# A recurrent LSTM and spiking kernel: one activation for gates i and g, one wait at h, one copy of h, and another order of loads and seeds

### What does this kernel compute?

```python
def step(carry, xw_t):                      # the LSTM; xw_t is x @ Wx + b
    prev_h, prev_c = carry
    a = xw_t + prev_h @ Wh
    i = jax.nn.sigmoid(a[:, :Hdim])
    f = jax.nn.sigmoid(a[:, Hdim:2 * Hdim])
    o = jax.nn.sigmoid(a[:, 2 * Hdim:3 * Hdim])
    g = jnp.tanh(a[:, 3 * Hdim:])
    next_c = f * prev_c + i * g
    next_h = o * jnp.tanh(next_c)
    return ((next_h, next_c), next_h)
...
def step(carry, wx_t):                      # the spiking layer; wx_t is x @ W.T
    ut, st = carry
    ut = a * (ut - st) + (1.0 - a) * (wx_t + st @ Vz)
    st = spike_boxcar(ut - THRESHOLD)
    return ((ut, st), st)
...
x = x + _L0_cond_ref(x, cond_1024, L0_cond_Wx, L0_cond_Wh, L0_cond_b)
x = x + _L1_cond_ref(x, L1_cond_W, L1_cond_V, L1_cond_alpha, cond_1024, cond_1024)
```

### What does the change do?

- Gate g's bank and the bank that holds the turned i become one two-bank tile, and one activation with scale 0.25 takes the tanh of both. The g columns of both weight matrices and g's bias are doubled at the start, so that the same scale fits.
- The two factors of the scan lie in one tile, where that activation writes them with one access pattern.
- The tanh of o and the tanh of c count up one semaphore, and the multiplication that makes h waits once.
- h of a chunk's last step is written once, into the last slot, which the next chunk's first step reads; before, it was also written into slot 0.
- VectorE's waits for the matmuls and seeds behind its turns of wy, g and o stand ahead of the forget part instead of behind the scan.
- The small inputs come in one transfer, the order of the first loads and of GpSimd's preparations differs, the first seeds are made without bias matmuls (VectorE adds the bias), and there are 25 warm-up matmuls where there were 14.

```diff
-WARM_UPS, WARM_SEEDS, WARM_COLS = 14, 4, 512
+WARM_UPS, WARM_SEEDS, WARM_COLS = 25, 4, 512
...
-        scan_mul = sb("scan_mul", [128, KB, 3])
-        scan_add = sb("scan_add", [128, KB, 3])
+        scan_in = sb("scan_in", [128, 2, HALVES + 1, BATCH, 3])
+        scan_line = scan_in[:, :, :, :, :].rearrange("p n k b s -> p (n k b s)")
+        add_line, mul_line = (scan_line[:, lo:lo + 3 * KB] for lo in (1, 3 * (KB + BATCH)))
+        scan_add, scan_mul = (a.rearrange("p (m s) -> p m s", s=3) for a in (add_line, mul_line))
+        ig_tanh = scan_in[:, :, 0:HALVES, :, 2]
...
-        unit_ps = bank("unit_ps")
+        pair_ps = ctx.enter_context(nc.psum_tensor("pair_ps", [128, 2, 512], F32))
+        unit_ps, g_bank = pair_ps[:, 0], pair_ps[:, 1]
+        ig_ps = pair_ps[:, :, 0:HB].rearrange("p n (k r) -> p n k r", r=C)
...
+        def last_h(s):
+            return s if s else STEPS
...
             dve.wait_ge(i_summed, t + 1)
-            nc.vector.transpose(it_ps, i_ps[:, 0:HB]).then_inc(it_ready, 1)
+            nc.vector.transpose(it_ps, i_ps[:, 0:HB]).then_inc(ig_parts, 1)
...
+            if spiking and s == 1:
+                dve.wait_ge(wy_summed, t0)
+            if s == 2:
+                dve.wait_ge(g_multiplied, t0 + STEPS)
+                dve.wait_ge(g_set, t0)
+            if s == 3:
+                dve.wait_ge(o_multiplied, t0 + STEPS)
+                dve.wait_ge(o_set, t0)
             dve.wait_ge(forget_parts, 2 * (t + 1))
             nc.vector.scalar_tensor_tensor(out=scan_add[:, :, 2], in0=tf[:, :], scalar=1.0, in1=c_half[:, :],
                                            op0=ALU.add, op1=ALU.mult).then_inc(scan_parts, 1)
-            dve.wait_ge(scan_parts, 3 * (t + 1))
+            dve.wait_ge(scan_parts, 2 * (t + 1))
...
             if s == 2:
-                dve.wait_ge(g_multiplied, t0 + STEPS)
-                dve.wait_ge(g_set, t0)
                 turn(g_next[:, :, :], gi_ps).then_inc(g_turned, STEPS)
...
-            dve.wait_ge(o_ready, t + 1)
-            dve.wait_ge(tanh_ready, t + 1)
-            nc.vector.scalar_tensor_tensor(out=h_of((s + 1) % STEPS), in0=gate_o, scalar=1.0,
-                                           in1=by_half(c_tanh), op0=ALU.add, op1=ALU.mult).then_inc(h_ready, 1)
-            if s == STEPS - 1:
-                nc.vector.scalar_tensor_tensor(out=h_of(STEPS), in0=gate_o, scalar=1.0,
-                                               in1=by_half(c_tanh), op0=ALU.add,
-                                               op1=ALU.mult).then_inc(h_kept, STEPS)
+            dve.wait_ge(h_parts, 2 * (t + 1))
+            nc.vector.scalar_tensor_tensor(out=h_of(s + 1), in0=gate_o, scalar=1.0, in1=by_half(c_tanh),
+                                           op0=ALU.add, op1=ALU.mult).then_inc(h_ready, 1)
...
-                act.wait_ge(it_ready, t + 1)
-                nc.scalar.activation(by_half(scan_add[:, :, 1]), batch_rows(it_ps),
-                                     ACT.Tanh, scale=0.25).then_inc(scan_parts, 1)
-                act.wait_ge(g_summed, t + 1)
-                nc.scalar.activation(by_half(scan_mul[:, :, 2]), g_ps[:, :, lo:hi],
-                                     ACT.Tanh, scale=0.5).then_inc(scan_parts, 1)
+                act.wait_ge(ig_parts, 2 * (t + 1))
+                nc.scalar.activation(ig_tanh, ig_ps[:, :, :, lo:hi], ACT.Tanh, scale=0.25).then_inc(scan_parts, 1)
                 act.wait_ge(o_summed, t + 1)
                 nc.scalar.activation(by_half(to[:, :]), o_ps[:, :, lo:hi],
-                                     ACT.Tanh, scale=0.25).then_inc(o_ready, 1)
+                                     ACT.Tanh, scale=0.25).then_inc(h_parts, 1)
                 act.wait_ge(c_ready, t + 1)
-                nc.scalar.activation(c_tanh, scan[:, :, 2], ACT.Tanh, scale=0.5).then_inc(tanh_ready, 1)
+                nc.scalar.activation(c_tanh, scan[:, :, 2], ACT.Tanh, scale=0.5).then_inc(h_parts, 1)
...
         def pool_chunk(pool, ending, more, t0, stored=None):
-            pool.wait_ge(h_kept, t0)
+            pool.wait_ge(h_ready, t0 + 1)
...
-            pe.wait_ge(ones_ready, 1)
-            pe.wait_ge(bias_doubled, 3)
             pe.wait_ge(first_in, 16)
             pe_first_seeds(pe)
```

More of the change, by code:

```diff
@@ L42, with build @@
 WIDE = PAD + BATCH + PAD
-def build(nc, x, cond, wx, wh, bias, bias_lines, bias_units, wt, v, eye, noteye, alpha_row, alpha_unit, out):
+BIAS_FI, BIAS_GO, COND, ALPHA = 0, 2 * HB, 2 * HB + 2 * HALVES, 2 * HB + 2 * HALVES + KB
+SMALL = ALPHA + HALVES
+def build(nc, x, small, wx, wh, wt, v, eye, noteye, alpha_row, out):
     with ExitStack() as ctx:
@@ L66, in build @@
         noteye_sb = sb("noteye_sb", [128, HALVES, HID])
-        bias_row = sb("bias_row", [1, ZW])
+        small_sb = sb("small_sb", [128, SMALL])
         bias_fi = sb("bias_fi", [128, 2, HB])
         bias_go = sb("bias_go", [128, 2, HALVES])
-        ones = sb("ones", [1, ROWS])
+        raw_fi = small_sb[:, BIAS_FI:BIAS_GO].rearrange("p (n c) -> p n c", n=2)
+        raw_go = small_sb[:, BIAS_GO:COND].rearrange("p (n k) -> p n k", n=2)
+        cond_sb, a_raw = small_sb[:, COND:ALPHA], small_sb[:, ALPHA:SMALL]
         idle_bf = sb("idle_bf", [128, WARM_COLS], BF16)
@@ L74, in build @@
         oma_row = sb("oma_row", [128, HID])
-        a_raw = sb("a_raw", [128, HALVES])
         a_unit = sb("a_unit", [128, KB])
-        cond_sb = sb("cond_sb", [128, KB])
         x_load = sb("x_load", [128, HALVES, ROWS])
@@ L107, in build @@
         out_unit = sb("out_unit", [128, HALVES, ROWS])
-        f_ps, i_ps, o_bank, g_bank = bank("f_ps"), bank("i_ps"), bank("o_ps"), bank("g_ps")
-        unit_ps = bank("unit_ps")
+        f_ps, i_ps, o_bank = bank("f_ps"), bank("i_ps"), bank("o_ps")
+        pair_ps = ctx.enter_context(nc.psum_tensor("pair_ps", [128, 2, 512], F32))
+        unit_ps, g_bank = pair_ps[:, 0], pair_ps[:, 1]
         it_ps, c_tanh = unit_ps[:, 0:HB], unit_ps[:, 2 * HB:2 * HB + KB]
+        ig_ps = pair_ps[:, :, 0:HB].rearrange("p n (k r) -> p n k r", r=C)
         scan_flat = unit_ps[:, HB:HB + 3 * KB]
         scan = scan_flat.rearrange("p (m s) -> p m s", s=3)
-        g_ps, o_ps = (b[:, 0:HALVES * ROWS].rearrange("p (k r) -> p k r", r=ROWS) for b in (g_bank, o_bank))
+        g_ps, o_ps = (b[:, 0:HALVES * C].rearrange("p (k r) -> p k r", r=C)[:, :, 0:ROWS] for b in (g_bank, o_bank))
         rec_ps = bank("rec_ps")
@@ L135, in build @@
         wh_in = sem("wh_in")
-        cond_in = sem("cond_in")
-        bias_in = sem("bias_in")
-        weights_in = sem("weights_in")
+        small_in = sem("small_in")
+        alpha_in = sem("alpha_in")
+        eye_in = sem("eye_in")
+        v_in = sem("v_in")
+        wt_in = sem("wt_in")
         idle_ready = sem("idle_ready")
-        ones_ready = sem("ones_ready")
         bias_doubled = sem("bias_doubled")
         table_ready = sem("table_ready")
+        g_doubled = sem("g_doubled")
         setup = sem("setup")
@@ L151, in build @@
         first_seeded = sem("first_seeded")
+        first_set = sem("first_set")
         g_multiplied = sem("g_multiplied")
@@ L169, in build @@
         i_summed = sem("i_summed")
-        g_summed = sem("g_summed")
         o_summed = sem("o_summed")
         ft_ready = sem("ft_ready")
-        it_ready = sem("it_ready")
-        o_ready = sem("o_ready")
+        ig_parts = sem("ig_parts")
         forget_parts = sem("forget_parts")
@@ L177, in build @@
         c_ready = sem("c_ready")
-        tanh_ready = sem("tanh_ready")
+        h_parts = sem("h_parts")
         h_ready = sem("h_ready")
-        h_kept = sem("h_kept")
         y_ready = sem("y_ready")
@@ L202, in product, with product_unit @@
             return last
-        def product_unit(ps, right, w, gate, cols):
+        def product_unit(ps, right, w, gate, cols, start=False):
             for m in range(HALVES):
@@ L209, in product_unit @@
                         last = nc.tensor.matmul(ps[C * j:C * (j + 1), m, cols], w[:, k, lo:lo + C], right(k),
-                                                start=False, stop=k == HALVES - 1, skip_group_check=True)
+                                                start=start and m == 0 and k == 0, stop=k == HALVES - 1,
+                                                skip_group_check=True)
             return last
@@ L215, in pe_first_seeds @@
             pe.wait_ge(x_doubled, STEPS)
[L216 to L229, removed]
+            product(f_ps, ROWS, lambda k: x_seed[:, k, :], wx_sb, True, F).then_inc(first_seeded, 1)
+            product(i_ps, ROWS, lambda k: x_seed[:, k, :], wx_sb, True, I).then_inc(first_seeded, 1)
+            product_unit(o_ps, lambda k: x_seed[:, k, :], wx_sb, O, slice(0, ROWS), True).then_inc(first_seeded, 1)
+            pe.wait_ge(g_doubled, 1)
+            product_unit(g_ps, lambda k: x_seed[:, k, :], wx_sb, G, slice(0, ROWS), True).then_inc(first_seeded, 1)
         def pe_x(ps, gate, halves=range(HALVES)):
```

(118 more changed lines are left out.)

### What did one profiled run look like?

The page is one execution under the profiler, slowest core; times in us unless marked ns, Lnnn a source line. Parts: engine busy times, 40 slices in busy tenths (PEclk is TensorE's granted clock), DMA queues, the critical chain, the costliest instruction groups (busy, mean ns, idle before and its releaser), DMA issues. The chain is left out here.

```text
span 2105.0 us, 311959 instructions
## 1 busy us (share of the span) xinstructions
PE 1880.0 (89%) x135610; PEld 1640.4 (78%) x135610; DVE 1668.1 (79%) x10258; ACT 1037.0 (49%) x6659; POOL 958.2 (46%) x4368
## 2 busy tenths in 40 slices
PE   6998898989898998989898989989898989899987
PEld 5777777777777777777777777778777777777776
DVE  2888788888888888888888888888888878788887
ACT  2555454545454544545454545454454545454554
POOL 2444444444444444444444444444444444444444
PEclk7999999999999999999999999999999999999999
DMA  2000000000000000000000000000000000000000
GB/s 67 3 3 2 3 2 3 2 3 2 3 3 3 3 3 3 3 3 3 3 2 3 2 3 2 3 3 3 2 3 3 3 3 3 3 2 3 2 3 3
DMA packets 75597, 8.80 MB, mean 4 GB/s; under 512 B 74433, under 2 KB 74689, under 8 KB 75202
## 3 DMA queue, kind: packets, MB, share of 16 engines
q1 hardware_dynamic: 74880, 7.51, 2.6%
q10 hardware_dynamic: 578, 0.08, 0.0%
HBM read 5.46 MB, written 2.10 MB: 4 GB/s over the span
## 5 line engine op out<-in xcount | busy, mean ns | idle before, releaser
L199 PE MATMUL f_ps<-wh_sb,h_pad 128*8 128x64 f32 x16384 | 421.8, 220 | 147.3 <-DVE h_pad L350 133.8
L403 ACT ACTIVATE tf<-ft 128x4 f32<-128x4 f32 x1024 | 210.7, 206 | 608.5 <-DVE ft L321 608.5
L209 PE MATMUL o_ps<-h_pad,wh_sb 128*32 128x2 f32 x32768 | 484.3, 174 | 7.4 <-issue 7.4
L199 PE MATMUL rec_ps<-v_sb,spikes 128*2 128x64 f32 x16400 | 463.2, 219 | 5.2 <-DVE spikes L314 4.0
L209 PE MATMUL g_ps<-h_pad,wh_sb 128*32 128x2 f32 x32768 | 466.3, 172 | 1.0 <-issue 1.0
L199 PEld LDWEIGHTS f_ps<-wh_sb,h_pad 128*8 128x8 f32 x16384 | 245.0, 89 | 262.0 <-DVE h_pad L350 241.0
L209 PEld LDWEIGHTS g_ps<-h_pad,wh_sb 128*32 128x32 f32 x32768 | 432.0, 111 | 1.0 <-issue 1.0
L199 PE MATMUL i_ps<-wh_sb,h_pad 128*8 128x64 f32 x16384 | 418.9, 220 | 0.0
L209 PEld LDWEIGHTS o_ps<-h_pad,wh_sb 128*32 128x32 f32 x32768 | 398.4, 108 | 7.8 <-issue 7.8
L431 POOL TENSOR_TENSOR decay<-u,a_unit 128x4 f32<-128x4 f32 x1024 | 204.1, 199 | 206.2 <-DVE u L311 206.1
L350 DVE SCALAR_TENSOR_TENSOR h_pad<-to,unit_ps 128x4 f32<-128x4 f32 x1024 | 162.2, 158 | 159.6 <-ACT unit_ps L415 120.0
(11 more groups left out here) (83 smaller groups left out, 2730.7 us busy)
## 6 DMA issues: line engine op xcount, KB each, us to landing
x_load<-x SPq DMA_DIRECT2D x257, 8.0 KB, 1.6
out<-out_unit SPq DMA_DIRECT2D x256, 8.0 KB, 1.4
wx_sb<-wx SPq DMA_DIRECT2D x1, 1024.0 KB, 5.4
wh_sb<-wh SPq DMA_DIRECT2D x1, 1024.0 KB, 7.8
v_sb<-v SPq DMA_DIRECT2D x1, 256.0 KB, 4.1
noteye_sb<-noteye SPq DMA_DIRECT2D x1, 256.0 KB, 4.3
eye_sb<-eye SPq DMA_DIRECT2D x1, 256.0 KB, 4.5
wt_sb<-wt SPq DMA_DIRECT2D x1, 256.0 KB, 5.7
```

The costliest lines, as they stand in the source:

```text
L199: last = nc.tensor.matmul(ps[C * j:C * j + rows, 0:HB], left(k), w[:, k, lo:lo + HB], start=start and k == 0, stop=k == HALVES - 1, skip_g ...
L209: last = nc.tensor.matmul(ps[C * j:C * (j + 1), m, cols], w[:, k, lo:lo + C], right(k), start=False, stop=k == HALVES - 1, skip_group_chec ...
L403: nc.scalar.activation(by_half(tf[:, :]), batch_rows(ft[:, :]), ACT.Tanh, scale=0.25).then_inc(forget_parts, 1)
```

### What were the times without the change?

| | before |
|---|---|
| measured time, three runs | 2105.0 us (2104.1 to 2105.99) |
| profiled execution, time / span | 2107.55 us / 2105.0 us |
| TensorE busy | 1880.0 us (89%) |
| VectorE busy | 1668.1 us (79%) |
| ScalarE busy | 1037.0 us (49%) |
| GpSimd busy | 958.2 us (46%) |
| granted TensorE clock, mean | 0.991 |

### What happened to the run time?

New time over old: 0.9404, so faster.

The changed kernel takes 1979.47 us (1978.05 to 1981.66, four runs) where the kernel before takes 2105.09 us: a ratio of 0.9404 with a 95% interval of 0.9388 to 0.9421, 125.6 us less. The profiled execution took 1981.66 us, its span is 1979.9 us and the granted TensorE clock 0.994.

A forecast was written before the change was run, and what follows sets the result against it. The prediction took the latency of the chain from one h to the next as the bound. Savings of 36 + 20 + 15 + 4 = 75 us, less 10, led to 2040 us, with 2000 to 2085 us holding 8 times in 10.

The forecast's parts named there:

- the kind of bound: Whole kernel: latency of the chain from one h to the next, 1,024 times, not an engine's throughput; about 1.99 us a step.
- the one wait in front of h: Gap between tanh of c and h, 0.10 us: one wait gives up to 70 us; a third of it taken, 20 us.
- the write to PSUM: Rival for the gap between tanh of c and h: if this write costs the other 0.07 us, one wait gives nothing.
- The joint activation: Tanh of i and g in mid-step: scan starts about 0.035 us earlier per step, 36 us less in all.
- The way to a slower kernel: Tanh of i and g over two banks costs 0.34 us: scan later, 102 us more, about 2192 us; slower given 0.08.
- The second copy of h: Between h and VectorE's other work, 0.08 us once per chunk; matmuls hide a little, so 15 us of 20 saved.
- The deduction for a full TensorE: 10 us taken off the summed saving for steps in which TensorE is nearly full.
- The start: Beginning of the kernel: fewer small loads and no bias matmuls give some 4 us, uncertain because of a lower granted clock.

### Why was the prediction wrong in size?

- **The direction and the kind of bound were right.** The kernel was taken to be bound by the latency of the chain from one h to the next, so that time comes only out of gaps on that chain. It became 125.6 us faster while VectorE's busy time fell by 25 us, from 1668.1 to 1642.9 us, and a chunk lost 0.45 us in its stretches.
- **The main cause is the one wait in front of h, and it was mis-sized.** The prediction read the gap of 0.10 us between the tanh of c and h, said that one wait gives up to 70 us if the second wait is the cause and nothing if the write to PSUM is, and took a third, 20 us, with nothing in the rows that speaks for a third. The second wait is the cause: with two waits put back into the changed kernel the gap is 0.10 us again and the time rises by 83 us (2065.59 us), and with one added wait that had long been met it rises by 83 us as well (2064.37 us), while the tanh of c goes to PSUM in all of them. In the traces the wait for the tanh of c is then an instruction of its own between that tanh and h; it starts 0.04 us after the tanh and h 0.07 us behind it, where h with one wait starts 0.03 us after the tanh. 72 us are 0.07 us in each of 1,024 steps; 17 us more are stalls of VectorE that the profile calls "issue", and some 13 us come back as the scan is shorter. This term alone, 60 us too small, puts the time below the forecast range.
- **The joint activation was priced well, by its own stretch.** The prediction expected the scan 0.035 us earlier a step, 36 us, by the bound of the forget part. With two activations put back the kernel took 40 us more (2023.99 us), and from before to after the stretch from the turn of f to the scan fell by 31 us. What it had no term for is that the scan itself became longer in two steps of four, 0.21 and 0.23 us instead of 0.19 us, which takes 14 us back. The way to a slower kernel that it named, an activation over two banks at twice the cost, did not come: the joint one takes 0.18 us, one of the two before 0.17 us.
- **The second copy of h was about right.** It was put at 15 us; put back, it cost 9 us (1990.32 us), though it lengthens the stretch from h to the next turn of f by 18 us: two stalls of some 7 us are absent with it, which nobody foresaw.
- **The moved waits were not priced at all.** They were described as part of the change and given no term. Put back at the turns they cost 13 us (1996.8 us). The turn of g then starts 0.20 instead of 0.12 us after the scan, and the seed matmuls behind it hold TensorE when f's matmuls could start: 18 us. New stalls called "issue" add 11.6 us; a shorter scan in one step (9 us) and two stalls fewer in each loop pass (7 us) take off more than that.
- **The deduction for a full TensorE had the wrong place.** 10 us were taken off because TensorE is nearly full in some steps. That loss is real when the wait is merged alone: the kernel before with one wait at h and nothing else gained 48 us (2060.73 us), and one step in four gave its 0.07 us back to the seed matmuls. In the whole change the moved waits let those matmuls start before h, and nothing has to be taken off.
- **The start** was put at 4 us and gave about 5.5 us: the thirteenth h comes at 52.22 instead of 59.09 us, and 1.4 us of that are twelve shorter steps. It was read from the traces and not run by itself.
- **The parts do not add up singly.** What each cost when put back, 83, 40, 13 and 9 us, with 5.5 us of the start, makes some 150 us and not 126 us. The one wait is worth 83 us on top of the other parts and 48 us without them, so part of its worth comes only together with the other parts; one step in four, where the turn of g stood in the way, points to the moved waits, and no run had just these two.

What stays open: why the scan takes 0.21 to 0.23 us instead of 0.19 us in some steps of the changed kernel, and why VectorE stalls at a few fixed places of each loop pass, which differ from kernel to kernel. Not run: two waits in front of h with the one for the tanh of c on h itself. The forget part suggests that this order costs nothing: in the loop of the changed kernel it starts 0.03 us after the tanh of f with an earlier wait as a separate instruction before it as well as without, and 0.10 us or more after it in the 14 first steps where the wait for that tanh is the separate one.

### What carries over to other kernels?

Where a chain of short instructions sets the time, compare the gaps in front of the instructions with each other: h had 0.10 us behind its releaser where the scan had 0.03 us, and what differed was a second wait, with the one that ends last as an instruction of its own. Let the producers count up one semaphore where two of them feed one instruction on that chain, and put waits that will long have been met in front of an earlier instruction that is waiting anyway. When a gain of this kind comes out smaller than gap times steps, look at what else must start in the same gap on the next engine; here it was a turn whose matmuls stood in front of those of the chain.

### What did the runs show of the hardware?

- Where the wait that ended last stood on a separate instruction of VectorE, the instruction behind it started 0.10 us after the releaser's end (0.04 us to the separate one, 0.07 us from there); where it stood on the instruction itself, 0.03 us. So it was at h, as medians of 1,024 steps, in the three kernels with two waits there against the changed kernel, and at the forget part of the changed kernel in 14 first steps (0.10 us or more) against the other steps. A wait added in front of h that had been met for over 1 us cost 0.07 us a step in this way.
- 1,024 more wait instructions came with more stalls of VectorE inside a loop pass of twelve chunks, 62 instead of 21 in front of the turn of f, 25.4 instead of 13.1 us. Whether it is the length of the loop's code was not tried.
- A tanh of eight elements a partition from two PSUM banks took 0.18 us, one of four from one bank 0.17 us.
